# Flamingo two-layer block on one core: order of the second attention's start and end, and the wait of the first down product

## Chip, cores and metric

One NeuronCore of a Trainium2 chip (trn2) runs the whole program in one launch. The metric is the device time of that launch in microseconds (us); the kernel before has a median of 1520.15 us over 3 runs (1519.91 to 1520.46).

## What is computed

The input x has 4 batches of 256 rows with 512 columns, 1024 rows in 8 tiles of 128. The context has 4 x 64 rows. Two layers follow one another, each an attention on the context and a feed-forward stage, all added to x through a gate:

```python
x = x + tanh(g_xattn[0]) * L0_xattn(layernorm(x), ctx)      # 32 heads, 4 kv heads, keys = context + x itself
x = x + tanh(g_ffn[0])   * L0_ffn(layernorm(x))             # silu(gate) * up, 1376 wide, scales ag, au, ad
x = x + tanh(g_xattn[1]) * L1_xattn(layernorm(x), ctx)      # 32 heads, 8 kv heads, rms norm of q and k
x = x + tanh(g_ffn[1])   * L1_ffn(layernorm(x))             # silu(gate) * up, 1792 wide
# L1_xattn: q = rms(h @ Wq.T) * qnorm; k = rms(ctx @ Wk.T) * knorm; v = ctx @ Wv.T
#           out = softmax(q @ k.T / sqrt(128) + mask) @ v @ Wo.T
```

All of it is fp32. The kernel keeps that precision by splitting each operand into a high part (`_hi`) and a remainder (`_lo`) and multiplying hi x hi, hi x lo and lo x hi.

## The kernel before, in words

The whole program is written as one list of instructions per engine, by hand: TensorE (PE), VectorE (DVE), ScalarE (ACT), GpSimd (POOL) and SyncE (SP, which only issues the loads). The engines meet at semaphores alone; each works through its own list in order. So the order of the work around the change is simply the order of the calls in `pe_...`, `ac_...`, `ve_...` and `po_...`.

**The loop of the second attention.** The stage runs over 32 units: 8 kv heads by 4 batches, in pairs of kv heads `jj`, 8 units `i` each. A unit has 4 query heads for 256 rows of one batch. For a unit, PE makes the queries (`pe_q1`, 24 matmuls for each of 2 parts, banks `bank_a` and `bank_b`), the scores together with the squares of q (`pe_s1`, in `bank_s`), the transposed probabilities (`pe_p1T`, bank `t1_bank` = bank_t[0]), the values times the output weights (`pe_vw`, bank `w1_bank` = bank_t[1]) and the product of both (`pe_o1`, two row tiles, bank `o1_bank` = bank_t[2]). Units overlap: unit i is transposed and finished while the scores of i+2 and the queries of i+3 are made.

Each product in PSUM is taken out by two engines: ACT copies the high part (`ac_q1_hi`, `ac_vw`, `ac_p1T`), DVE subtracts it for the low part (`ve_q1`, `ve_vw`, `ve_p1T`). `ac_q1_twice` makes a doubled copy of the high queries. For the softmax ACT copies the correction part of the scores (`ac_cross`), DVE reduces the squares and adds (`ve_s1`, which ends with `q_var` in part 1), POOL takes the power -1/2 (`po_rms`) and multiplies and masks the logits (`po_log_rms`, `po_log_mask`), DVE takes the maximum (`ve_log_max`, tile mx), POOL subtracts it (`po_log_sub`), ACT takes the exponential (`ac_exp1`, tile prob), DVE sums and inverts (`ve_rec1`) and POOL normalizes (`po_norm1`). `ve_add1` adds the finished tile to x and frees `o1_bank` for the next one.

**Start of the stage (`pe_attn1`, `ac_attn1`, `ve_attn1`, `po_attn1`).** The last four row tiles of x still come out of the first feed-forward stage, so their layer norm runs here: statistics and `ln_out` on DVE (`ve_ln_stats`, `ve_ln_norm`), the power on POOL (`po_ln`), transposes on PE (`pe_ln`), `xT_hi` on ACT (`ac_ln`), `xT_lo` on DVE (`ve_ln_lo`). These calls stand between those of units 0 to 2. The first iteration of the loop follows.

**End of the stage (`pe_tail1`, `pe_tail1_ffn` and their counterparts).** The last units are interleaved with the layer norm of the first four row tiles of x, and with the first halves of the gate and up products of the second feed-forward stage. `pe_gu_gate_hi` makes the gate product's high part for 256 columns, `pe_gu_rest` the up product's high part and then the low parts of both. `ac_gu` copies the fp16 weights of a chunk to `gu_hi`. The banks of the first chunk are `bank_a` and `bank_b`; the layer norm's transposes of tiles 0 and 1 had used `bank_b` and `bank_s[0]`.

**The feed-forward stage (`pe_ffn`).** Per chunk of 128 inner columns: gate and up products, silu on ACT, h on DVE, its split, and the down product (`pe_down`), which adds into four banks, one per row tile `q`. For the second feed-forward stage these banks are bank_t[0], bank_t[1], bank_t[2] and `bank_o`; the third is the bank that the last `pe_o1` of the attention had used. Before, `x_done` (a wait until the last `ve_add1` is done) stands ahead of the whole first down product.

## Time and profile before

| | us |
|---|---|
| median of 3 runs | 1520.15 |
| the profiled execution | 1519.7 |
| its span in the trace | 1517.5 |
| PE busy | 1503.8 (99%) |
| DVE busy | 1055.1 (70%) |
| ACT busy | 800.9 (53%) |
| POOL busy | 517.5 (34%) |

The span is the time from the first to the last recorded instruction. The busy time of an engine is the sum in which at least one of its instructions runs. A row of a timeline gives the start, the duration, the engine, the source line, the operation, the tiles (written <- read), and in brackets how long the engine had been idle and what ended that; several equal instructions in a row are drawn together (xN). Matmuls are pipelined: a row of 0.28 us can be followed by the next one 0.12 us after its start. DVE and ACT also take up the next instruction up to 0.1 us ahead of the recorded end of the one before. The granted clock of PE is 1.00 throughout both stretches that the change touches.

### The profile page before, as it was taken

Reading aid. Unit: us, or ns where it says so; the run is one execution under the profiler, and the core shown is the slowest. Engines: PE = TensorE matmul, PEld = TensorE weight load, DVE = VectorE, ACT = ScalarE, POOL = GpSimd, SP = SyncE. Lnnn points to the kernel's source line nnn. Section 1 sums busy time; section 2 is a strip of 40 time slices with the busy share of each in tenths; the row PEclk is TensorE's granted clock in tenths of the full one; section 3 lists DMA queues with packets and bytes.
Section 4 is the critical chain, followed back from the end, with each engine's and each line's share of the span. In section 5 each row is a group of like instructions: output and inputs, shape, how many; then the busy total and the mean of one; then the engine's idle time right before and its main releaser. Section 6 shows DMA issues by size and latency. Waiting matters only on the chain.

```text
span 1517.5 us, 23309 instructions
## 1 busy us (share of the span) xinstructions
PE 1503.8 (99%) x8624; PEld 1325.0 (87%) x8624; DVE 1055.1 (70%) x2268; ACT 800.9 (53%) x1622; POOL 517.5 (34%) x397
## 2 busy tenths in 40 slices
PE   9999999999999999999999999999999999999999
PEld 8888888888888888888888889899999999988887
DVE  4787778876788677888841516888888888884233
ACT  6554455544455454545543334656656665665443
POOL 4121111211112111111254445767766775640000
PEclk9999999999999999999999999999999999999999
DMA  5000100001000000000033234111111210003332
GB/s 189 29 15 29 42 29 17 26 15 42 29 29 28 15 15 29 29 22 14 29 105 104 83 118 126 43 42 57 56 43 43 70 43 22 18 15 73 73 73 90
DMA packets 102488, 74.62 MB, mean 49 GB/s; under 512 B 33904, under 2 KB 89200, under 8 KB 102384
## 3 DMA queue, kind: packets, MB, share of 16 engines
q1 hardware_dynamic: 102384, 73.23, 16.4%
q8 instruction: 65, 1.06, 0.3%
q14 instruction: 39, 0.32, 0.1%
HBM read 71.12 MB, written 2.10 MB: 48 GB/s over the span
## 4 chain that ended last, share of the span: by engine, by line
PE 96%; DVE 2%; ACT 1%; POOL 0%; DMA 0%; issue 0%; SPq 0%; DVEq 0%; POOLq 0%; ACTq 0%
PE bank_a L517 20%; PE bank_s L517 9%; PE bank_b L517 8%; PE bank_s L562 7%; PE bank_t L1592 6%; PE bank_b L626 6%; PE bank_t L626 6%; PE bank_t L1222 5%; PE bank_t L517 4%; PE bank_s L1547 4%; PE bank_t L599 3%; PE bank_t L1581 3%; PE bank_s L613 2%; PE bank_s L610 2%; PE bank_s L611 2%; PE bank_s L599 2%
## 5 line engine op out<-in xcount | busy, mean ns | idle before, releaser
L1112 POOL TENSOR_TENSOR prob<-prob,ones 128x256 f32<-128x256 f32 x64 | 39.3, 614 | 579.9 <-ACT prob L831 579.9
L517 PE MATMUL bank_a<-xT_hi,wq_hi 128*128 128x256 f32 (+1 forms) x504 | 169.1, 335 | 0.9 <-DVE xT_lo L496 0.6
L517 PE MATMUL bank_a<-xT_hi,wq_lo 128*128 128x256 f32 (+1 forms) x504 | 168.9, 335 | 0.0
L517 PE MATMUL bank_a<-xT_lo,wq_hi 128*128 128x256 f32 (+1 forms) x504 | 168.8, 335 | 0.0
L957 DVE TENSOR_REDUCE nmax<-bank_s 128x1 f32<-128x320 f32 x256 | 115.5, 485 | 71.2 <-PE bank_s L562 71.2
L831 ACT ACTIVATE prob<-bank_s,nmax 128x320 f32<-128x320 f32 x256 | 133.9, 535 | 27.2 <-DVE nmax L957 27.2
L886 ACT ACTIVATE oT_hi<-bank_s 128x512 fp32r<-128x512 f32 x62 | 37.1, 598 | 142.9 <-PE bank_s L613 142.9
L517 PEld LDWEIGHTS bank_a<-xT_hi,wq_hi 128*128 128x128 f32 x504 | 95.4, 189 | 13.3 <-DVE xT_lo L496 1.1
L517 PEld LDWEIGHTS bank_a<-xT_lo,wq_hi 128*128 128x128 f32 x504 | 95.4, 189 | 11.1
L517 PEld LDWEIGHTS bank_a<-xT_hi,wq_lo 128*128 128x128 f32 x504 | 95.4, 189 | 9.7
L985 DVE SCALAR_TENSOR_TENSOR x_sb<-bank_b,gain,x_sb 128x512 f32<-128x512 f32 x128 | 94.9, 741 | 0.4 <-PE bank_b L626 0.3
L985 DVE SCALAR_TENSOR_TENSOR x_sb<-bank_t,gain,x_sb 128x512 f32<-128x512 f32 x128 | 94.8, 741 | 0.0
L1964 DVE TENSOR_TENSOR vw_lo<-bank_t,vw_hi 64x512 fp32r<-64x512 f32 x128 | 87.5, 684 | 2.0
L517 PE MATMUL bank_s<-xT_lo,gu_hi 128*128 128x512 f32 (+1 forms) x224 | 86.0, 385 | 0.0
L517 PE MATMUL bank_s<-xT_hi,gu_hi 128*128 128x512 f32 (+1 forms) x224 | 86.0, 385 | 0.0
L1322 ACT ACTIVATE h_hi<-h 128x512 fp32r<-128x512 f32 x49 | 31.0, 632 | 102.3 <-DVE h L1372 51.2
L1000 DVE TENSOR_TENSOR oT_lo<-bank_s,oT_hi 128x512 fp32r<-128x512 f32 x62 | 42.9, 691 | 60.5 <-ACT oT_hi L886 60.5
L1750 ACT ACTIVATE vw_hi<-bank_t 64x512 fp32r<-64x512 f32 x128 | 75.7, 592 | 14.2 <-PE bank_t L1581 12.0
L1085 POOL TENSOR_TENSOR gu_lo<-stage,gu_hi 128x1024 fp32r<-128x1024 f32 x22 | 52.8, 2400 | 88.7 <-ACT gu_hi L1299 88.7
L992 DVE TENSOR_TENSOR pT_lo<-bank_t,pT_hi 128x512 fp32r<-128x512 f32 x124 | 80.0, 686 | 1.9
L882 ACT ACTIVATE pT_hi<-bank_s 128x512 fp32r<-128x512 f32 x62 | 37.1, 598 | 83.1 <-PE bank_s L599 83.1
L1085 POOL TENSOR_TENSOR wq_lo<-stage,wq_hi 128x1024 fp32r<-128x1024 f32 x32 | 77.0, 2406 | 8.9 <-ACT wq_hi L807 8.7
(339 smaller groups left out, 4878.7 us busy)
## 6 DMA issues: line engine op xcount, KB each, us to landing
stage<-in_wq SPq DMA_DIRECT2D x16, 512.0 KB, 3.9
stage<-in_wo SPq DMA_DIRECT2D x16, 512.0 KB, 3.5
stage<-in_wq1T SPq DMA_DIRECT2D x16, 512.0 KB, 3.7
stage<-in_wo1T SPq DMA_DIRECT2D x16, 512.0 KB, 3.7
stage<-in_wg0T SPq DMA_DIRECT2D x22, 256.0 KB, 3.0
stage<-in_wu0T SPq DMA_DIRECT2D x22, 256.0 KB, 3.4
stage<-in_wd0T SPq DMA_DIRECT2D x22, 256.0 KB, 3.5
stage<-in_wg1T SPq DMA_DIRECT2D x28, 128.0 KB, 2.4
```

Of the source, the lines that this page charges most:

```text
L517: mm = pe.matmul(out_ap, a(c), b(c), start=first and c == chunks[0] and n == 0, stop=last and c == chunks[-1] and n == len(passes) - 1)
L562: mm = pe.matmul(bank_s[j % 2][:, 0:KVL0], q[:, s, q0:q0 + P], kk[:, b, :], start=n == 0, stop=n == 2)
L599: mm = pe.transpose(pT_bank_of(i, step, last)[:, j * P:(j + 1) * P], pT_chunk(i, j, c), ident[:, :])
L626: mm = pe.matmul(wo_bank[c][:, :], o[:, q0:q0 + P], w[:, par, hh, :], start=n == 0, stop=n == 2)
L831: ac.activation(prob[:, i % 2, j, 0:KVL0], bank_s[j % 2][:, 0:KVL0], ACT.Exp, bias=nmax[:, j:j + 1], accum_out=rsum[:, i % 2, j:j + 1]).th ...
L957: ve.tensor_reduce(nmax[:, j:j + 1], bank_s[j % 2][:, 0:KVL0], AX_X, ALU.max, negate=True).then_inc(a_max, 1)
L985: ve.scalar_tensor_tensor(out=x_sb[:, t, :], in0=wo_bank[c][:, :], scalar=gain[:, i % 2, j:j + 1], in1=x_sb[:, t, :], op0=ALU.mult, op1=AL ...
L992: ve.tensor_tensor(pT_lo[:, c, :], bank[:, :], f32(pT_hi[:, c, :]), ALU.subtract).then_inc(a_tlo, 1)
L1085: po.tensor_tensor(dst, src, f32(hi), ALU.subtract).then_inc(done, 1)
L1222: mm = pe.matmul(ffn_acc[n][q][:, :], t[h][:, par, q * P:(q + 1) * P], t[w][:, par, :], start=f == 0 and k == 0, stop=f == nf - 1 and k == ...
L1592: mm = pe.matmul(o1_bank[:, :], p[:, hp, c * P:(c + 1) * P], w[:, i // 2 % 2, i % 2, hp, :], start=hp == 0 and k == 0, stop=hp == 1 and k ...
L1964: ve.tensor_tensor(vw_lo[rows, a, b, c, :], w1_bank[rows, :], f32(vw_hi[rows, a, b, c, :]), ALU.subtract).then_inc(b_wlo, 1)
```

## The change

Names are as above. The change has four parts.

1. **Start.** On DVE the maximum of unit 0 goes behind the layer norm of the last two tiles, the low part of the queries goes ahead of the sum of unit 0, the low part of those last two tiles goes ahead of the scores of unit 1, and the low part of the queries of unit 2 goes ahead of the last `ve_vw`. In the first iteration DVE does `ve_p1T` and the first half of `ve_s1` before the maximum of unit 1. POOL takes the power for the layer norm ahead of the subtraction. PE makes the second part of the queries of unit 2 ahead of the last `pe_vw`, and waits for the last low tile only ahead of the queries of unit 3. ACT does the two copies of the layer norm before the doubled copy, and takes the exponential of unit 0 after the last two of those copies; a new exponential of one column into a new tile `exp_first` stands where that of unit 0 stood.
2. **End.** PE makes the last `pe_vw` ahead of the gate product; ACT copies the second chunk's weights ahead of the last `ac_vw`; DVE does the second half of the scores of unit 7 ahead of the addition to x of unit 5's second tile.
3. **`pe_gu_rest`.** The up product's high part waits for one low tile less than before; the low parts wait for both.
4. **`pe_down`.** For chunk 0 the wait `x_done` now stands ahead of the row tile whose bank it protects: the first in the first feed-forward stage (as before), the third in the second one.

```diff
--- before.py
+++ after.py
@@ -88,6 +88,7 @@
         ln_rstd = sb(ctx, "ln_rstd", [P, NT])
         ln_bias = sb(ctx, "ln_bias", [P, NT])
         neg_half = sb(ctx, "neg_half", [P, NT])
+        exp_first = sb(ctx, "exp_first", [P, 1])
         ones = sb(ctx, "ones", [P, 1])
         neg_one = sb(ctx, "neg_one", [P, 2])
         eps = sb(ctx, "eps", [P, 2])
@@ -1200,8 +1201,9 @@
 
         def pe_gu_rest(pe, n, m, ms, c0, lo_done):
             t, cols = ffn_t[n], slice(c0, c0 + SEQ)
+            pe.wait_ge(l_lo, lo_done - 1)
+            pe_gu_hi(pe, n, ms, 1, c0)
             pe.wait_ge(l_lo, lo_done)
-            pe_gu_hi(pe, n, ms, 1, c0)
             for w, banks, done in ((0, ffn_g[n], F[n]["gate"]), (1, ffn_u[n], F[n]["up"])):
                 for c in range(KC):
                     mm = pe.matmul(banks[ms % 2][:, cols], t["gu_hi"][:, ms % 2, w, c, :], xT_lo[:, c, cols],
@@ -1209,7 +1211,7 @@
                 if c0:
                     mm.then_inc(done, 1)
 
-        def pe_down(pe, n, m, ms):
+        def pe_down(pe, n, m, ms, x_done, x_bank):
             nf, t, s = NFS[n], ffn_t[n], F[n]
             par, f, half = ms % 2, ms % nf, ms // nf
             pe.wait_ge(s["h_lo"], m + 1)
@@ -1218,6 +1220,8 @@
             for q in range(4):
                 if f == 0 and half == 1:
                     pe.wait_ge(s["x"], q + 1)
+                if ms == 0 and ffn_acc[n][q] is x_bank:
+                    x_done(pe)
                 for k, (h, w) in enumerate(passes):
                     mm = pe.matmul(ffn_acc[n][q][:, :], t[h][:, par, q * P:(q + 1) * P], t[w][:, par, :],
                                    start=f == 0 and k == 0, stop=f == nf - 1 and k == len(passes) - 1)
@@ -1277,14 +1281,12 @@
                 if finish:
                     pe.wait_ge(F[n]["h_lo"], m + 1)
                     pe_ln(pe, *finish, (ffn_g[n][ms % 2], ffn_u[n][ms % 2]))
-                if ms == 0:
-                    x_done(pe)
                 if n == 0 and ms == 2 * NF0 - 2:
                     pe.wait_ge(F[0]["h"], 2 * NF0 + 1)
                     pe_krow(pe, 0, kv1_bank)
                 if n == 0 and ms == 2 * NF0 - 1:
                     pe_v1(pe, 0, 0, bank_s[0])
-                pe_down(pe, n, m, ms)
+                pe_down(pe, n, m, ms, x_done, (bank_b, o1_bank)[n])
                 if finish:
                     pe.wait_ge(l_lo, NT * finish[0] + 2 * finish[1] + 2)
             steps(pe, NFS[n], step)
@@ -1620,6 +1622,8 @@
             if ahead2:
                 pe_s1(pe, jj, i + 2, 0)
                 pe_vw(pe, jj, i // 2 + 1, i % 2 * 2)
+            if jj == 0 and i == 0:
+                pe.wait_ge(l_lo, 3 * NT)
             if ahead3:
                 pe_q1(pe, jj, i + 3, 0)
             pe_o1(pe, jj, i, 0)
@@ -1664,9 +1668,9 @@
             pe_p1T(pe, jj, 6, True)
             pe.wait_ge(b_add, 2 * BATCH * KV1 - 1)
             pe_ln_tile(pe, 3, 1, ln3_banks[0][1])
+            pe_vw(pe, jj, 3, 3)
             pe.wait_ge(l_hi, x0)
             pe_gu_gate_hi(pe, 1, 0, 0, 0)
-            pe_vw(pe, jj, 3, 3)
             pe_gu_rest(pe, 1, 0, 0, 0, x0)
             pe.wait_ge(b_add, 2 * BATCH * KV1)
             pe_gu_half(pe, 1, 1, 1, 0, x0)
@@ -1709,9 +1713,9 @@
             pe_q1(pe, 0, 2, 0)
             pe_s1(pe, 0, 1, 1)
             pe_ln(pe, 2, 3, ln2_banks)
+            pe_q1(pe, 0, 2, 1)
             pe_vw(pe, 0, 0, 3)
-            pe_q1(pe, 0, 2, 1)
-            pe.wait_ge(l_lo, 3 * NT)
+            pe.wait_ge(l_lo, 3 * NT - 1)
             for jj in range(KV1 // 2 - 1):
                 for i in range(UNITS1):
                     pe_unit1(pe, jj, i, False)
@@ -1876,8 +1880,8 @@
             ac_ln_norm_tile(ac, 3, 1, 7)
             ac_ln(ac, 3, 0, ln3_banks[0])
             ac_p1T(ac, jj, 6)
+            ac_gu(ac, 1, 1, 1, 0, 0)
             ac_vw(ac, jj, 3, 3)
-            ac_gu(ac, 1, 1, 1, 0, 0)
             ac_ln_norm(ac, 3, 1, 8)
             ac_exp1(ac, jj, 7)
             ac_ln(ac, 3, 1, ln3_banks[1])
@@ -1895,16 +1899,19 @@
             ac_q1(ac, 0, 1, 0)
             ac_cross(ac, 0, 0, 1)
             ac_vw(ac, 0, 0, 1)
-            ac_q1(ac, 0, 1, 1)
+            ac_q1_hi(ac, 0, 1, 1)
             ac_ln(ac, 2, 2, ln2_banks)
+            ac_q1_twice(ac, 0, 1, 1)
             ac_cross(ac, 0, 1, 0, first=True)
             ac_vw(ac, 0, 0, 2)
-            ac_exp1(ac, 0, 0, first=True)
+            ac.wait_ge(s_half, 4)
+            ac.activation(exp_first[:, :], neg_half[:, 0:1], ACT.Exp)
             ac_q1(ac, 0, 2, 0)
             ac_cross(ac, 0, 1, 1)
             ac_ln(ac, 2, 3, ln2_banks)
+            ac_exp1(ac, 0, 0, first=True)
+            ac_q1(ac, 0, 2, 1)
             ac_vw(ac, 0, 0, 3)
-            ac_q1(ac, 0, 2, 1)
             for jj in range(KV1 // 2 - 1):
                 for i in range(UNITS1):
                     ac_unit1(ac, jj, i, False)
@@ -1996,11 +2003,17 @@
 
         def ve_unit1(ve, jj, i, last):
             ahead2, ahead3 = not (last and i + 2 >= UNITS1), not (last and i + 3 >= UNITS1)
-            if not (last and i + 1 >= UNITS1):
+            begin = jj == 0 and i == 0
+            if not begin:
                 ve_log_max(ve, jj, i + 1)
             ve_p1T(ve, jj, i)
+            if begin:
+                ve.wait_ge(b_var, 2)
             if ahead2:
                 ve_s1(ve, jj, i + 2, 0)
+            if begin:
+                ve_log_max(ve, jj, i + 1)
+            if ahead2:
                 ve_vw(ve, jj, i // 2 + 1, i % 2 * 2)
             if not (last and i + 1 >= UNITS1):
                 ve_rec1(ve, jj, i + 1)
@@ -2049,8 +2062,8 @@
             ve_add1(ve, jj, 5, 0)
             ve_rec1(ve, jj, 6)
             ve_vw(ve, jj, 3, 2)
+            ve_s1(ve, jj, 7, 1)
             ve_add1(ve, jj, 5, 1)
-            ve_s1(ve, jj, 7, 1)
             ve_ln_lo(ve, 3, 0, ln3_banks[0])
             ve_p1T(ve, jj, 6)
             ve_ln_stats(ve, 3, 1, x3)
@@ -2087,16 +2100,16 @@
             ve_q1(ve, 0, 1, 1)
             ve_ln_lo(ve, 2, 2, ln2_banks)
             ve_ln_stats(ve, 2, 3, lambda t: x_after[2](ve, t))
-            ve_log_max(ve, 0, 0)
             ve_s1(ve, 0, 1, 0)
             ve_ln_norm(ve, 2, 3)
+            ve_log_max(ve, 0, 0)
             ve_vw(ve, 0, 0, 2)
+            ve_q1(ve, 0, 2, 0)
             ve_rec1(ve, 0, 0)
-            ve_q1(ve, 0, 2, 0)
+            ve_ln_lo(ve, 2, 3, ln2_banks)
             ve_s1(ve, 0, 1, 1)
-            ve_ln_lo(ve, 2, 3, ln2_banks)
+            ve_q1(ve, 0, 2, 1)
             ve_vw(ve, 0, 0, 3)
-            ve_q1(ve, 0, 2, 1)
             for jj in range(KV1 // 2 - 1):
                 for i in range(UNITS1):
                     ve_unit1(ve, jj, i, False)
@@ -2195,8 +2208,8 @@
             po_rms(po, 0, 0)
             po_log_rms(po, 0, 0)
             po_log_mask(po, 0, 0)
+            po_ln(po, 2, 3)
             po_log_sub(po, 0, 0)
-            po_ln(po, 2, 3)
             po_norm1(po, 0, 0, first=True)
             po_rms(po, 0, 1)
             po_log_rms(po, 0, 1)
```

**DVE, first iteration of the second attention.** Tiles: q1T_lo, vw_lo, p1T_lo and xT_lo are low parts; bank_s,q_ss are the squares; logit the scores; mx the maximum. Before:

```order
L1923 TENSOR_TENSOR q1T_lo<-bank_a,kq 128x512
L1940 SCALAR_TENSOR_TENSOR bank_s,q_ss<-bank_s,ident 128x128 x4
L1943 TENSOR_TENSOR logit<-bank_s,logit 128x2x128
L1946 TENSOR_SCALAR q_var<-q_ss 128x8
L496 TENSOR_TENSOR xT_lo<-bank_t,xT_hi 128x4x128 x2
L1964 TENSOR_TENSOR vw_lo<-bank_t,vw_hi 64x512 x2
L1923 TENSOR_TENSOR q1T_lo<-bank_b,kq 128x512
L1951 TENSOR_REDUCE mx<-logit 128x8
L1929 TENSOR_TENSOR p1T_lo<-bank_t,p1T_hi 128x512
L1940 SCALAR_TENSOR_TENSOR bank_s,q_ss<-bank_s,ident 128x128 x4
L1943 TENSOR_TENSOR logit<-bank_s,logit 128x2x128
```

With the change:

```order
L497 TENSOR_TENSOR xT_lo<-bank_t,xT_hi 128x4x128 x2
L1947 SCALAR_TENSOR_TENSOR bank_s,q_ss<-bank_s,ident 128x128 x4
L1950 TENSOR_TENSOR logit<-bank_s,logit 128x2x128
L1953 TENSOR_SCALAR q_var<-q_ss 128x8
L1930 TENSOR_TENSOR q1T_lo<-bank_b,kq 128x512
L1971 TENSOR_TENSOR vw_lo<-bank_t,vw_hi 64x512 x2
L1936 TENSOR_TENSOR p1T_lo<-bank_t,p1T_hi 128x512
L1947 SCALAR_TENSOR_TENSOR bank_s,q_ss<-bank_s,ident 128x128 x4
L1950 TENSOR_TENSOR logit<-bank_s,logit 128x2x128
L1958 TENSOR_REDUCE mx<-logit 128x8
L1971 TENSOR_TENSOR vw_lo<-bank_t,vw_hi 64x512 x2
```

The two xT_lo rows stand ahead of the squares; the last q1T_lo stands ahead of vw_lo; and mx has moved behind p1T_lo and the next squares and logit.

**DVE, end of the second attention**, from the last vw_lo but one to the last. Before:

```order
L1964 TENSOR_TENSOR vw_lo<-bank_t,vw_hi 64x512 x2
L1970 SCALAR_TENSOR_TENSOR x_sb<-bank_t,tg,x_sb 128x512
L1940 SCALAR_TENSOR_TENSOR bank_s,q_ss<-bank_s,ident 128x128 x4
L1943 TENSOR_TENSOR logit<-bank_s,logit 128x2x128
L1946 TENSOR_SCALAR q_var<-q_ss 128x8
L496 TENSOR_TENSOR xT_lo<-bank_b,xT_hi 128x4x128
L496 TENSOR_TENSOR xT_lo<-bank_s,xT_hi 128x4x128
L1929 TENSOR_TENSOR p1T_lo<-bank_t,p1T_hi 128x512
L408 BN_STATS ln_stats<-x_sb 128x6 x2
L418 BN_AGGR ln_mv<-ln_stats 128x2 x2
L420 TENSOR_SCALAR ln_var<-ln_mv 128x2
L1964 TENSOR_TENSOR vw_lo<-bank_t,vw_hi 64x512 x2
```

With the change:

```order
L1971 TENSOR_TENSOR vw_lo<-bank_t,vw_hi 64x512 x2
L1947 SCALAR_TENSOR_TENSOR bank_s,q_ss<-bank_s,ident 128x128 x4
L1950 TENSOR_TENSOR logit<-bank_s,logit 128x2x128
L1953 TENSOR_SCALAR q_var<-q_ss 128x8
L1977 SCALAR_TENSOR_TENSOR x_sb<-bank_t,tg,x_sb 128x512
L497 TENSOR_TENSOR xT_lo<-bank_b,xT_hi 128x4x128
L497 TENSOR_TENSOR xT_lo<-bank_s,xT_hi 128x4x128
L1936 TENSOR_TENSOR p1T_lo<-bank_t,p1T_hi 128x512
L409 BN_STATS ln_stats<-x_sb 128x6 x2
L419 BN_AGGR ln_mv<-ln_stats 128x2 x2
L421 TENSOR_SCALAR ln_var<-ln_mv 128x2
L1971 TENSOR_TENSOR vw_lo<-bank_t,vw_hi 64x512 x2
```

Only the addition to x (x_sb) has moved, from ahead of the squares to behind q_var.

**PE, the last product of the second attention and the first down product** (bank_t <- wd_hi), with the semaphores waited for; b_acc counts the additions to x. Before:

```order
L1592 MATMUL bank_t<-vw_hi,wk_lo 128x512
L1222 MATMUL bank_t<-wd_hi,h_hi 128x512 [waits f1_wd_hi,f1_h_lo,b_acc]
L1222 MATMUL bank_t<-wd_hi,h_lo 128x512
L1222 MATMUL bank_t<-wd_hi,h_hi 128x512
L1222 MATMUL bank_t<-wd_hi,h_lo 128x512
L1222 MATMUL bank_t<-wd_hi,h_hi 128x512
L1222 MATMUL bank_t<-wd_hi,h_lo 128x512
L1222 MATMUL bank_s<-wd_hi,h_hi 128x512
L1222 MATMUL bank_s<-wd_hi,h_lo 128x512
```

With the change:

```order
L1594 MATMUL bank_t<-vw_hi,wk_lo 128x512
L1226 MATMUL bank_t<-wd_hi,h_hi 128x512 [waits f1_wd_hi,f1_h_lo]
L1226 MATMUL bank_t<-wd_hi,h_lo 128x512
L1226 MATMUL bank_t<-wd_hi,h_hi 128x512
L1226 MATMUL bank_t<-wd_hi,h_lo 128x512
L1226 MATMUL bank_t<-wd_hi,h_hi 128x512 [waits b_acc]
L1226 MATMUL bank_t<-wd_hi,h_lo 128x512
L1226 MATMUL bank_s<-wd_hi,h_hi 128x512
L1226 MATMUL bank_s<-wd_hi,h_lo 128x512
```

The wait for b_acc has moved from the first down matmul to the fifth.

## Rows read from the trace of the kernel before

**Rows 1.** Stretches of the run: us, busy of PE, PEld, DVE, ACT, POOL, then clock.
```profile
949.00:965.00 16.00, 13.95 (x104) 12.47 (x103) 14.84 (x42) 11.18 (x20) 8.83 (x9) 1.00 0.00 1
...
975.00:1328.00 353.00, 353.00 (x2513) 331.95 (x2513) 295.62 (x869) 217.06 (x383) 246.56 (x173) 1.00 0.15 45
...
1345.00:1355.00 10.00, 8.49 (x56) 6.89 (x55) 9.32 (x24) 6.50 (x11) 6.38 (x8) 1.00 0.12 26
```

**Rows 2.** Waits of PE, end of the second attention.
```profile
PE bank_s L1193 <- issue: 0.7, 1, 0.7
```

**Rows 3.** Timeline of PE, start of the second attention: start, us, what.
```profile
951.46 0.39 PE L1581 MATMUL bank_t<-wo_hi,v_lo 128*128 128x512 f32 x1
...
952.49 0.38 PE L517 MATMUL bank_a<-xT_hi,wq_hi 128*128 128x256 f32 x1 [0.64 <-DVE xT_lo L496]
...
972.36 0.50 PE L1592 MATMUL bank_t<-vw_hi,p1T_hi 128*128 128x512 f32 x1 [1.07 <-DVE x_sb L1970]
```

**Rows 4.** Timeline of DVE, same stretch.
```profile
950.12 0.69 DVE L1923 TENSOR_TENSOR q1T_lo<-bank_b,kq 128x512 fp32r<-128x512 f32 x1
...
951.14 1.29 DVE L496 TENSOR_TENSOR xT_lo<-bank_t,xT_hi 128x512 fp32r<-128x512 f32 x2 [0.33 <-ACT xT_hi L486]
...
956.46 1.00 DVE L471 TENSOR_SCALAR ln_out<-x_sb,ln_mv,ln_rstd 128x512 f32<-128x512 f32 x2 [0.54 <-POOL ln_rstd L425]
...
961.66 0.16 DVE L1946 TENSOR_SCALAR q_var<-q_ss 128x8 f32<-128x8 f32 x1
...
966.08 0.69 DVE L1951 TENSOR_REDUCE mx<-logit 128x8 f32<-128x512 f32 x1 [1.02 <-POOL logit L2125]
...
967.28 0.29 DVE L1940 SCALAR_TENSOR_TENSOR bank_s<-bank_s,ident 128x128 f32<-128x128 f32 x1
...
968.57 1.40 DVE L1964 TENSOR_TENSOR vw_lo<-bank_t,vw_hi 64x512 fp32r<-64x512 f32 x2
...
971.56 0.74 DVE L1970 SCALAR_TENSOR_TENSOR x_sb<-bank_t,tg,x_sb 128x512 f32<-128x512 f32 x1
```

**Rows 5.** Timeline of ACT, the same stretch and the second feed-forward stage's start.
```profile
953.11 1.28 ACT L1770 ACT_TABLE_LOAD   x1
...
955.79 0.63 ACT L1770 ACTIVATE prob<-logit 128x512 f32<-128x512 f32 x1 [1.40 <-POOL logit L2129]
...
967.92 0.63 ACT L1770 ACTIVATE prob<-logit 128x512 f32<-128x512 f32 x1 [0.72 <-POOL logit L2129]
...
1360.24 1.28 ACT L1320 ACT_TABLE_LOAD   x1
...
1361.53 0.60 ACT L1320 ACTIVATE silu<-bank_a 128x512 f32<-128x512 f32 x1
```

**Rows 6.** Timeline of DVE and chain of waits, unit 1 of the loop.
```profile
984.18 0.74 DVE L1970 SCALAR_TENSOR_TENSOR x_sb<-bank_t,tg,x_sb 128x512 f32<-128x512 f32 x1
...
986.33 1.39 PE bank_t L1592 x6
```

**Rows 7.** Timeline of DVE, end of the second attention.
```profile
1346.11 0.75 DVE L1970 SCALAR_TENSOR_TENSOR x_sb<-bank_t,tg,x_sb 128x512 f32<-128x512 f32 x1
...
1351.46 0.99 DVE L420 TENSOR_SCALAR ln_var<-ln_mv 128x2 f32<-128x2 f32 x1
...
1352.36 1.40 DVE L1964 TENSOR_TENSOR vw_lo<-bank_t,vw_hi 64x512 fp32r<-64x512 f32 x2
...
1365.49 0.75 DVE L1970 SCALAR_TENSOR_TENSOR x_sb<-bank_t,tg,x_sb 128x512 f32<-128x512 f32 x1 [0.56 <-PE bank_t L1592]
```

**Rows 8.** Timeline of POOL, the same stretch.
```profile
1351.15 1.27 POOL L2125 TENSOR_TENSOR logit<-logit,mask_sb 128x512 f32<-128x512 f32 x1
```

**Rows 9.** Timeline of PE, the same stretch.
```profile
1353.87 0.47 PE L1592 MATMUL bank_t<-vw_hi,p1T_hi 128*128 128x512 f32 x1
...
1366.30 0.50 PE L1222 MATMUL bank_t<-wd_hi,h_hi 128*128 128x512 f32 x1 [0.84 <-DVE x_sb L1970]
```

**Rows 10.** Timelines of DVE and PE, second feed-forward stage, step 1.
```profile
1369.76 1.00 DVE L471 TENSOR_SCALAR ln_out<-x_sb,ln_mv,ln_rstd 128x512 f32<-128x512 f32 x2
...
1371.92 1.03 PE L477 MATMUL bank_s<-ident,ln_out 128*128 128x128 f32 x8
```

## The prediction, made before the change was run

> **What bounds the kernel now.** I read the table of engines first: PE is busy 1503.8 of 1517.5 us, so only PE's pauses can be won. The table by stretches then says where they are: none in the loop of the second attention, 353.00 us with PE busy 353.00 [rows 1]; but 16.00 - 13.95 = 2.05 us around the loop's entry and 1.51 us at its end. The timelines of PE add 1.07 us just behind the first stretch [rows 3] and 0.84 us ahead of the first down product [rows 9]. Together the recorded pauses of the stretches that the change touches are 5.5 us. A pause costs a little more than is recorded, as the matmul before it is drawn to the end of its pipeline: at the first one the starts are 952.49 - 951.46 = 1.03 us apart where 0.23 is usual (six matmuls of this size take 1.39, [rows 6]), so 0.80 is lost and 0.64 recorded [rows 3].
>
> What stands behind the pauses is DVE, not PE. In 949 to 965 DVE is busy 14.84 of 16 us [rows 1], and each of PE's pauses there ends with a DVE instruction. So a new order wins at the start only what it takes out of DVE's own idle time. That is the key to the sum.
>
> **The start: DVE's list from 951 to 972.** PE's last pause ends when `ve_add1` (start 971.56) has freed `o1_bank`; PE starts 0.80 later, at 972.36 [rows 3, 4]. I follow DVE up to that addition.
>
> From xT_lo (951.14) to the addition (971.56) it is 20.42 us. DVE idles twice, 0.54 us for POOL's power and 1.02 us for POOL's mask [rows 4]. It takes up an instruction 0.09 us ahead of the recorded end of the one before (1351.46 + 0.99 against 1352.36, [rows 7]), so start to start these idles are 0.63 and 1.11, and the work is 20.42 - 1.74 = 18.68 us. The new order holds the same work. It starts earlier: ACT now makes xT_hi ahead of the doubled copy, so xT_lo waits only for DVE itself, 950.12 + 0.69 - 0.09 = 950.72 [rows 4]. Without idle the addition would start at 950.72 + 18.68 = 969.40.
>
> Now the idle of the new order. The 0.54 goes: POOL's power stands ahead of the subtraction, and DVE has the scores of unit 1 to do meanwhile. The 1.02 shrinks: from q_var to mx POOL's chain takes 966.08 - 961.66 = 4.42 us [rows 4], and DVE now fills it with q_var 0.07, q1T_lo 0.60, vw_lo 1.43, p1T_lo 0.60 and the scores of unit 2 at 1.29 (968.57 - 967.28), 3.99 together; 0.43 is left. (mx and p1T_lo share the 1.20 between 966.08 and 967.28; vw_lo is its 1.40 and a hand-over of 0.03.) A new one appears: from the start of mx to the end of ACT's exponential it is 967.92 + 0.63 - 966.08 = 2.47 us [rows 4, 5], DVE has only mx and vw_lo to do, 2.03, and 0.03 of signal, so it idles 0.47. Addition: 969.40 + 0.43 + 0.47 = 970.30 instead of 971.56. **Start: -1.26 us.**
>
> PE's own moves there (queries ahead of `pe_vw`, the weaker wait for xT_lo) do not add to this. They let PE arrive early at products that then wait: q_var starts at 951.14 + 10.52 - 0.42 - 0.63 + 1.20 = 961.81 in place of 961.66 (one idle out, the xT_lo pair in), so the scores of unit 1 are added about 961.9 and the last vw_lo ends about 963.9. I expect a pause of about 1 us ahead of each of `pe_s1` of unit 2 and `pe_vw` behind it.
>
> The bounds: below zero it goes only if something new is late (rivals); above, all recorded pauses of the start, 2.05 + 1.07 = 3.12, and 0.16 more for each of the five, 3.9. I take 1.26, nearest to the rows of DVE.
>
> The new column `exp_first` costs nothing: it carries the load of the exponential's tables, 1.28 us at 953.11, which ran ahead of the old wait as well [rows 5]; the column itself has no row, is bounded by 0 and by the 0.63 of a full exponential, and ACT has the room, as the old exponential stood idle 1.40 us there. The new exponential comes later, as the maximum of unit 0 now follows the layer norm. From that mx to the end of its exponential I take the same 2.47 us; DVE meanwhile has mx 0.60, vw_lo 1.43 and q1T_lo 0.60, 2.63. The margin of 0.16, less what ACT's two copies for the layer norm take of it, is the thinnest of the start.
>
> **The loop.** PE enters it 1.26 us earlier, DVE by 0 to 1.26. The addition of unit 1 ends at 984.18 + 0.74 = 984.92 and PE asks for it at 986.33 [rows 6], a margin of 1.41; even if DVE gained nothing, 0.15 would be left. Later units have more, as DVE is busy only 295.62 of 353.00 us [rows 1]. Cost 0.
>
> **The end.** PE waits 0.7 us for weights [rows 2], and the new places of `pe_vw` and of ACT's weight copy take this away. But `pe_o1` of unit 6 (1353.87, [rows 9]) needs the last vw_lo, which starts 1352.36 and takes 1.40 [rows 7]. PE would be there 1.5 us earlier and stand. So this part is worth what vw_lo gains. The addition now behind the scores puts q_var 0.75 - 0.09 = 0.66 earlier [rows 7], and with it POOL's chain, whose mask ended at 1351.15 + 1.27 = 1352.42 [rows 8]. ln_var ran into it: 0.99 us where the like instruction q_var takes 0.16, ended at 1352.45 [rows 4, 7]. I read that as held by POOL until 1352.42. The Trainium skill (SBUF — State Buffer, section "Who interferes with whom") says it as a rule: the port pair that DVE and GpSimd share is an exclusive lock for a whole instruction; by that rule, the trace agrees. With the mask ending at 1351.76, vw_lo starts at 1351.70 and `pe_o1` at 1353.21. **-0.66 us**, and the additions, copies and the silu behind it follow at the same distance. Had the hold nothing to do with POOL, this term would be 0; were all 1.51 us [rows 1] won, it would be 1.51.
>
> **The first down product.** Four of its eight matmuls now run ahead of the wait: 4 x 0.23 = 0.92 us of the pause, which lasts 0.84 recorded and 1.00 start to start (1366.30, [rows 9]). The addition would end at 1365.49 + 0.75 - 0.66 = 1365.58 [rows 7], PE has issued four by 1366.30 - 1.00 - 0.66 + 0.92 = 1365.56. **-0.92 us.** Lower bound 0 if h_lo were late, upper 1.00.
>
> Late next would be the transposes in step 1 of that stage: DVE's ln_out ends at 1369.76 + 1.00 = 1370.76, PE comes at 1371.92 [rows 10]; PE comes 1.58 earlier, DVE 0.66, margin 0.24. Nothing is queued behind it that is not on time.
>
> `pe_gu_rest` in the first feed-forward stage: its waits are met already, PE has no recorded pause there, so 0. No DMA changes; the weights of chunk 2 are requested earlier, as ACT frees their predecessor.
>
> **Sum.** 1.26 + 0.66 + 0.92 = 2.84 us. The profiled execution took 1519.7 us, 0.45 below the median; it would take 1516.9, and the median 1520.15 - 2.84 = 1517.3. 0.2%, about what a measurement of this kernel can tell from no change, is 3.04 us: the forecast lies just inside.
>
> **Rivals.**
> - *The start gives nothing* (16%): the exponential of unit 0 is late by over a microsecond beyond its 0.16 us, and all of DVE's list moves with it, as sum, xT_lo, squares and q_var now stand in one line behind it. For it: the thin margin. Against: POOL and ACT are half idle there. Only the end remains: 1520.15 - 1.58 = 1518.6.
> - *The table load holds ACT longer* (4%): from the load to the exponential it was 955.79 - 953.11 = 2.68 us. Were this the load's own time, the queries' copy (ready about 955.25) would start 0.5 us late and the start shrink to about 0.7: 1517.9. Against: at the other load the silu starts at 1361.53, 1.29 behind 1360.24 [rows 5], and the profile names POOL for the 1.40. The Trainium skill (ScalarE: Activation LUTs, "What ACT_TABLE_LOAD costs") gives 2.66 us for each switch, load and drain; by that rule, the silu's rows disagree.
> - *The hold by POOL does not shrink* (10%): the end gives 0.92 alone: 1520.15 - 1.26 - 0.92 = 1518.0.
> - *More than forecast* (14%): DVE's list is looser than its start times and half of the start's 3.9 us above 1.26 is won too: 1517.3 - 1.3 = 1516.0.
> - *The loop becomes DVE's* (3%), the slower side: with PE ahead by 1.26 us the margin of 1.41 at unit 1 must hold 32 times. It decides from the point at which DVE's addition is over 0.1 us late in each unit; if it were late by 0.3 in 28 units, 8.4 us: 1525.7. Against: the 84% above.
> - The forecast has 53%: 1517.3, own range 1516.8 to 1517.9.
>
> That the parts do not do what they say is excluded by the engine lists.
>
> **Range and chances.** 1516.2 to 1518.8 holds the forecast, the rivals at 1517.9, 1518.0 and 1518.6 and the nearer half of the better one; left out are some 10 to 15%. Faster by over 0.2% (below 1517.1): two in five of the forecast's 53% and the 14%, 0.35. Slower 0.03. Same 0.62.
>
> **What would show it.** Right, if after the change PE's recorded pause at the down product is under 0.2 us; the last vw_lo starts 0.66 us closer to the xT_lo pair ahead of it; ln_var there is near 0.7 us shorter; at the start PE stands about 1 us ahead of `pe_s1` and of `pe_vw` in unit 0, and the span from xT_lo to the first addition falls from 20.42 to about 19.6. Wrong, if a pause appears in the loop, or the exponential of unit 0 ends after 958.5 by this trace's clock, or the sum of the start exceeds 2.

## The result, and the profile after

The changed kernel takes 1527.26 us (median of 5, 1527.05 to 1528.92) where the kernel before takes 1520.06 in the same comparison (1518.98 to 1520.46): ratio 1.0056, 95% interval 1.0045 to 1.0066. It is 7.2 us **slower**; the forecast was 1517.3, range 1516.2 to 1518.8. The start, the end and the down product do what was worked out, within 0.2 us each. The loss is elsewhere: in matmuls that the change does not touch.

The first look goes to the header and the table of engines of the changed kernel:

```profile
span 1525.0 us, 23311 instructions
...
PE 1513.7 (99%) x8624; PEld 1321.5 (87%) x8624; DVE 1054.4 (69%) x2268; ACT 800.3 (52%) x1623; POOL 516.5 (34%) x397
```

Before, PE was busy 1503.8 of 1517.5 us with the same 8624 matmuls. PE's idle time fell, from 13.7 to 11.3 us. But its busy time rose by 9.9 us. No wait can do that: single matmuls take longer. The waits of PE (engine, line, what it waited for: total, times, longest) hold no new large one:

```profile
PE bank_t L1583 <- DVE vw_lo L1971: 0.8, 1, 0.8
PE bank_t L1594 <- issue: 0.6, 1, 0.6
PE bank_s L1549 <- DVE logit L1950: 0.6, 1, 0.6
PE bank_t L1594 <- DVE x_sb L1977: 0.3, 1, 0.3
```

The 1.07 us ahead of the first o1 product [rows 3] is 0.3, the 0.84 ahead of the down product [rows 9] has no row. (Lines of the new kernel are 1 to 13 higher than before.)

Next the groups of PE's instructions with shapes kept apart (out<-in, partitions x elements, count, busy us, mean ns of one). Before:

```profile
L517 PE MATMUL bank_a<-xT_hi,wq_hi 128*128 128x512 f32 x248 | 96.7, 390 | 0.3 <-DVE qT_lo L967 0.2
...
L517 PE MATMUL bank_s<-xT_hi,gu_hi 128*128 128x512 f32 x216 | 84.0, 389 | 0.0
...
L517 PE MATMUL bank_a<-xT_hi,wq_lo 128*128 128x256 f32 x256 | 72.3, 283 | 0.0
...
L626 PE MATMUL bank_b<-wo_lo,oT_hi 128*128 128x512 f32 x128 | 50.5, 395 | 0.0
```

After:

```profile
L518 PE MATMUL bank_a<-xT_hi,wq_hi 128*128 128x512 f32 x248 | 98.4, 397 | 0.2 <-DVE qT_lo L968 0.2
...
L518 PE MATMUL bank_s<-xT_hi,gu_hi 128*128 128x512 f32 x216 | 85.4, 396 | 0.0
...
L518 PE MATMUL bank_a<-xT_hi,wq_lo 128*128 128x256 f32 x256 | 71.9, 281 | 0.0
...
L627 PE MATMUL bank_b<-wo_lo,oT_hi 128*128 128x512 f32 x128 | 50.5, 395 | 0.0
```

Products of x with 512 columns take 7 ns more, those of x with 256 columns (second attention) 2 ns less, those of wo, without x, the same 395. (Some others without x do get slower, see the last section.) The weight loads of these products take 188 ns, where they took 189 to 191. From start to start it is clearer still: in the first feed-forward stage 594 of 626 matmuls of before follow the last one by 226 or 227 ns, after the change most do by 231 to 235. The stretches say it in another way. Here 60 to 700 is the first attention, 780 to 920 the first feed-forward stage, 980 to 1300 the loop of the second attention. Before:

```profile
60.00:700.00 640.00, 639.81 (x3457) 557.88 (x3456) 500.39 (x878) 324.68 (x803) 110.54 (x89) 1.00 0.08 25
780.00:920.00 140.00, 140.00 (x627) 116.10 (x626) 38.30 (x60) 51.54 (x73) 65.46 (x38) 1.00 0.35 105
980.00:1300.00 320.00, 320.00 (x2272) 300.60 (x2271) 269.81 (x797) 199.49 (x352) 225.16 (x157) 1.00 0.16 47
```

After:

```profile
60.00:700.00 640.00, 639.82 (x3423) 552.22 (x3422) 494.04 (x869) 321.25 (x796) 107.36 (x87) 1.00 0.08 25
780.00:920.00 140.00, 140.00 (x618) 113.75 (x617) 39.48 (x62) 51.21 (x73) 61.47 (x36) 1.00 0.34 100
980.00:1300.00 320.00, 319.67 (x2290) 300.41 (x2289) 271.53 (x799) 199.99 (x353) 227.35 (x160) 1.00 0.16 50
```

PE is busy all of 140.00 us both times, at a granted clock of 1.00, and gets through 618 matmuls instead of 627. In the loop it is the other way, 2290 instead of 2272. The rows of the changed stretches answer to [rows 1]: 14.35 busy of 16 at the entry (13.95 before), no pause in the loop, 9.35 of 10 at the end (8.49).

```profile
959.00:975.00 16.00, 14.35 (x108) 12.88 (x107) 15.74 (x48) 12.51 (x23) 8.90 (x9) 1.00 0.00 1
985.00:1338.00 353.00, 353.00 (x2532) 332.19 (x2531) 299.14 (x881) 219.97 (x389) 246.90 (x174) 1.00 0.15 45
1355.20:1365.20 10.00, 9.35 (x65) 8.19 (x64) 8.11 (x17) 5.31 (x10) 5.54 (x8) 1.00 0.13 28
```

**A ledger by matmuls.** All kernels here run 8624 matmuls, so the nth can be compared with the nth. There is one trace of each kernel. I take the starts in the two traces, with matmul 100 as zero (the first 18 us differ from one execution to the next, more of that at the end), at six places. Each column is what a kernel gains (-) or loses (+) in that part against the kernel before, in us:

```
part (end, us before)   attention 1  ffn 1   entry   loop    end+down  ffn 2    sum
                        738.8        951.0   973.4   1339.5  1380.1    1513.0
the change              +7.56        +3.18   -1.41   -2.61   -1.41     +2.97    +8.29
```

With 0.80 us less in the first 18 us this is 7.49, the difference of the spans (1525.0 - 1517.5). Entry and end show a gain of 2.82 us, where 2.84 was forecast; net 11.1 us come on top in the four parts whose instructions are untouched.

**What all stages share** is a place in memory. The diff adds a tile, `exp_first`, between `neg_half` and `ones`. Tiles are laid out one behind the other in the order of their declarations. The built programs give these starts (bytes within a partition; last column, distance from xT_hi):

```
              before    the change   distance before   distance now
xT_hi          32896         32896
neg_half      103392        103392
exp_first          -        103424
wq_hi         108416        108448   75520 = 295*256   75552
gu0_hi        108416        108448   75520             75552
wq1_hi        165760        165792   132864 = 519*256  132896
```

The 4 bytes take a place of 32, and all tiles behind them move by 32 bytes; x's transposes stand still. The experiments start from there.

### The profile page after: what moved, and what is told of

Same layout as the page of the kernel before. It is cut to its first block, busy times and chain, and to the rows that moved or that the text cites. A ratio compares the mean times of both kernels' runs of the same rounds, so it can differ in the third digit from the quotient of the medians.

```text
span 1525.0 us, 23311 instructions
## 1 busy us (share of the span) xinstructions
PE 1513.7 (99%) x8624; PEld 1321.5 (87%) x8624; DVE 1054.4 (69%) x2268; ACT 800.3 (52%) x1623; POOL 516.5 (34%) x397
## 4 chain that ended last, share of the span: by engine, by line
PE 94%; DVE 3%; POOL 1%; ACT 1%; issue 1%; DMA 0%; DVEq 0%; POOLq 0%; ACTq 0%
PE bank_a L518 20%; PE bank_s L518 9%; PE bank_b L518 7%; PE bank_s L563 7%; PE bank_b L627 6%; PE bank_t L627 6%; PE bank_t L1594 5%; PE bank_t L1226 5%; PE bank_t L518 4%; PE bank_t L600 3%; PE bank_s L1549 3%; PE bank_t L1583 2%; PE bank_s L612 2%; PE bank_s L614 2%; PE bank_s L611 2%; PE bank_s L600 2%
## 5 line engine op out<-in xcount | busy, mean ns | idle before, releaser
L518 PEld LDWEIGHTS bank_a<-xT_hi,wq_lo 128*128 128x128 f32 x504 | 94.8, 188 | 11.4
```

The lines of the kernel that those rows point to most:

```text
L518: mm = pe.matmul(out_ap, a(c), b(c), start=first and c == chunks[0] and n == 0, stop=last and c == chunks[-1] and n == len(passes) - 1)
```

## The experiments

Theories: **A**, the move of the tiles slows PE; **B**, the new order or the longer instruction stream does; **C**, the exponential on `exp_first` or the new place of the table load does.

**e1: the kernel before with nothing but the unused tile.**

```diff
         neg_half = sb(ctx, "neg_half", [P, NT])
+        exp_first = sb(ctx, "exp_first", [P, 1])
```

> The kernel before with one line more: the tile exp_first, declared where the change declares it and used by nothing. In the built program every tile declared behind it stands 32 bytes further in each partition (the matrices of weights, keys, values and gates go from a start divisible by 64 to one that is not). Theory A, the shift of the tiles makes PE's 512 column matmuls slower (227 ns from start to start before, 231 to 235 after): the whole loss comes with this line, 7.2 us that the change lost and what its new order won, so 1527 to 1530 us, and PE busy about 1514 us. Theory B, the order of the instructions or the longer instruction stream of PE causes it: 1520.1, as before. Theory C, the exponential on exp_first or the place of the table load causes it: 1520.1 as well.

Measured: 1531.48 us (1530.31 to 1532.75), ratio 1.0080 (1.0067 to 1.0094), PE busy 1515.7 us.

**e2: the change with its tile declared last.**

```diff
-        exp_first = sb(ctx, "exp_first", [P, 1])
...
         rinv1 = sb(r1, "rinv1", [P, TB * GH1])
+        exp_first = sb(r1, "exp_first", [P, 1])
```

> The changed kernel with exp_first declared as the last tile of the second attention, so that no other tile moves from its place in the kernel before; all instructions and their order are those of the change. Theory A (shift of tiles): the loss goes and the new order shows what it is worth, 1517.3 us by the prediction's sum of 2.84 us, 1518.5 if the start gives nothing, 1516 if more. Theory B (order or length of the instruction stream): 1527.3, as the change. Theory C (the instruction on exp_first): 1527.3.

Measured: 1516.05 us (1515.67 to 1518.13) against 1518.86 for the kernel before on the same chip, ratio 0.9982 (0.9973 to 0.9991): 2.81 us faster, where the sum said 2.84.

**e3: the kernel before, the unused tile ahead of x_sb.** All tiles move by 32 bytes together.

```diff
+        exp_first = sb(ctx, "exp_first", [P, 1])
         x_sb = sb(ctx, "x_sb", [P, NT, DM])
```

> The kernel before with the unused tile of one column declared ahead of x_sb, so that all tiles move by 32 bytes together, x's transposes too. Theory A1, what counts is where a matmul's two operands stand to each other (the projections' moving xT_hi stood still while the stationary weights moved): 1520.1. Theory A2, what counts is the start of each tile by itself: the loss of the change or more, 1528 to 1545. Theory B: 1520.1, as here no instruction is added either.

Measured: 1518.85 us, ratio 1.0000 (0.9991 to 1.0009).

**e4: the change with a tile of 64 bytes in the same place.**

```diff
-        exp_first = sb(ctx, "exp_first", [P, 1])
+        exp_first = sb(ctx, "exp_first", [P, 16])
```

> The changed kernel with exp_first of 16 columns in place of 1 (one is written, as before), so that all tiles behind it move by 64 bytes instead of 32 and the matrices start at a multiple of 64 bytes again. Theory A with 64 bytes as the unit that counts: 1517.3 us, the same as with exp_first declared last. Theory A with a larger unit, or the mere distance to the other tiles: 1527. Theories B and C: 1527.3.

Measured: 1525.46 us, ratio 1.0039 (1.0025 to 1.0053).

The ledger of these four:

```
                  attention 1  ffn 1   entry   loop    end+down  ffn 2    sum
e1, tile alone    +7.62        +3.19   -0.01   -2.61   +0.15     +3.17    +11.50
e2, tile last     -0.08        -0.04   -1.47   -0.01   -1.48     -0.01    -3.09
e3, all moved     -0.06        -0.04    0.00   +0.01   -0.05     -0.03    -0.17
e4, 64 bytes      +6.68        +2.72   -1.21   -4.28   -1.39     +2.82    +5.34
```

One unused line brings the whole loss (e1), and taking the move away from the change brings the forecast (e2). e1 and e2 add up to the change within 0.2 us in every part: 7.62 - 0.08 is 7.54 (7.56 measured), -2.61 - 0.01 is -2.62 (-2.61). B and C are out: e1 has neither a new instruction nor a new order. e3 says that a tile's own address does not count; what counts is where the tiles behind the new one stand to those ahead of it. Ahead of it stand x's transposes, but also x itself, the identity and the stages of the loads, and no run moves one of these alone. That it is x's transposes is argued, from the matmuls that change their pace (products with x and the few behind them, last section) and from e11 below. e4 refutes my guess that 64 bytes is the unit.

**e5 to e8: 128, 256, 96 and 192 bytes** (32, 64, 24 and 48 columns in the line of e4).

> The changed kernel with exp_first of 32 columns, so that all tiles behind it stand 128 bytes further than in the kernel before. In that kernel xT_hi and wq_hi are 75520 bytes apart, a multiple of 256. Theory P128, the distance counts by its rest to 128: 1516.1 us, as with exp_first declared last. Theory P256, by its rest to 256: slow, 1520 to 1527 us. In the second attention, where 32 bytes gave 2.6 us and 64 bytes 5.5 us back, a gain or a loss of its own, which the starts of PE's matmuls show.

> The changed kernel with exp_first of 64 columns, 256 bytes. Theories P128 and P256: 1516.1 us, each matmul at the pace of exp_first declared last. Theory of a larger period (512 bytes or the mere move away from the old place): slow, 1520 to 1527 us.

> The changed kernel with exp_first of 24 columns, 96 bytes. Theory P128: between the 32 and 64 byte runs, about 1526 us. Theory P256: anything slow, first attention and feed-forward stages at least 7 us over exp_first declared last. This is one point more of the pace by distance, stage by stage.

> The changed kernel with exp_first of 48 columns, 192 bytes. Theory P128: the same pace in every stage as with 64 bytes, 1525.5 us. Theory P256: another pace, 1518 to 1528 us.

Measured: 128 bytes 1529.17 us, ratio 1.0065 (1.0048 to 1.0082); 256 bytes 1516.98, ratio 0.9979 (0.9970 to 0.9989); 96 bytes 1528.85 and 192 bytes 1523.82 (one execution each). The ledger, now against e2, which has the same instructions; "shift" is the move against the kernel before, where the distance is a multiple of 256:

```
shift, bytes    attention 1  ffn 1   loop    ffn 2    sum of all
0    (e2)        0.00         0.00    0.00    0.00     0.00
32   (change)   +7.64        +3.22   -2.60   +2.98   +11.38
64   (e4)       +6.76        +2.76   -4.27   +2.83    +8.43
96   (e7)       +8.54        +3.53   -1.78   +2.67   +13.11
128  (e5)       +7.62        +3.37   -0.91   +2.60   +12.79
192  (e8)       +7.31        +1.96   -3.01   +1.72    +8.19
256  (e6)       +0.01        -0.03   +0.01   -0.03    -0.04
```

The pace comes back with 256 bytes and at no tried shift below it, in every stage, so the period is 256 (128 bytes and larger periods are refuted; P128 failed in e5, e7 and e8). Products with 512 columns want shift 0, those with 256 columns want 64 of the shifts tried. The number of columns, not the stage, makes this difference: the feed-forward weights are also multiplied with 256 columns of x, at the start and the end of the second stage, and there the starts are 119.8 ns apart in e2, 118.6 in the change and 116.9 in e4 (means of 86 intervals).

**e9: the end, the down product and `pe_gu_rest` alone**, the start as before, no tile.

```diff
+            pe_vw(pe, jj, 3, 3)
...
-            pe_vw(pe, jj, 3, 3)
...
-                if ms == 0:
-                    x_done(pe)
```

> The kernel before with the change's end, its down product and its pe_gu_rest, the start as before, and no exp_first, so that no tile moves. By the prediction's terms: end 0.66 and down product 0.92, 1.58 us under the kernel before and 1.26 us over the whole change with its tile last (measured 2.81 under the kernel before). In the starts of PE's matmuls: no gain up to unit 1 of the second attention, 0.6 by the last o1 products, 0.9 more by the down product. Rival, the end works only on top of the early start (PE's margin in the loop): under 1 us.

Measured: 1518.76 us, ratio 0.9994 (0.9986 to 1.0003), which tells it neither from no change nor from 1.58. The ledger does: 0.00 up to the loop's end, -1.54 at end and down product (-0.60 to the last o1 products, -0.94 behind them), -1.65 in all. So the end does not need the early start.

**e10: the change without the exponential on `exp_first`**, no tile.

```diff
-            ac.activation(exp_first[:, :], neg_half[:, 0:1], ACT.Exp)
```

> The changed kernel without the exponential on exp_first and without its tile (nothing moves). The table load then stands ahead of the first real exponential, which comes later than before. By the prediction's reading (load 1.29 us, 0.16 us of margin behind the maximum of unit 0): the start loses about 1.1 us, so 1517.2 us where exp_first declared last gave 1516.05. Rival, the load fits into ACT's idle time: no difference, 1516.1. It tells whether the instruction was worth having at all.

Measured: 1517.26 us, ratio 0.9988 (0.9979 to 0.9997). In the ledger the entry gains 0.03 instead of 1.47: the whole start goes, not 1.1 of it. ACT's timeline in e10, and DVE's and PE's rows behind it (start, us, what, idle before and its releaser):

```profile
956.56 1.28 ACT L1773 ACT_TABLE_LOAD   x1
957.86 0.63 ACT L1773 ACTIVATE prob<-logit 128x512 f32<-128x512 f32 x1
```

```profile
958.52 0.69 DVE L1961 TENSOR_REDUCE sum<-prob 128x8 f32<-128x512 f32 x1 [1.34 <-ACT prob L1773]
```

```profile
960.71 0.63 PE L1566 MATMUL bank_t<-ident,prob1n 128*128 128x128 f32 x4 [1.36 <-DVE xT_lo L496]
```

The load now stands in front of the real exponential, DVE waits 1.34 us for it, and PE 1.36 for DVE. The exponential follows the load's start by 1.30 us. The Trainium skill (ScalarE: Activation LUTs, "What ACT_TABLE_LOAD costs") gives about 2.66 us for a switch, of which the load itself about 1.28: the load's own part agrees with the row, the drain on top of it does not show here, as it did not at the silu [rows 5].

**e11: e2 with wq1_hi and wq1_lo moved by 64 bytes.** The tiles behind them move by 64 + 192 = 256 bytes, which by e6 keeps the pace.

```diff
+        sb(r1, "gap64", [P, 16])
         wq1_hi = sb(r1, "wq1_hi", [P, 2, KC, 2 * HD], F32R)
         wq1_lo = sb(r1, "wq1_lo", [P, 2, KC, 2 * HD], F32R)
+        sb(r1, "gap192", [P, 48])
```

> The changed kernel with exp_first declared last, and the second attention's query weights wq1_hi and wq1_lo alone moved by 64 bytes (an unused tile of 16 columns ahead of them, one of 48 behind them). Moving everything by 64 bytes made that attention's loop 4.3 us faster and all other stages slower. Theory A1, the distance of xT and the weights that are multiplied with it sets the pace: the loop gains 4.3 us, the other stages nothing, 1512 us. Rival, the gain came from another pair in the loop (logits, vw, o1) or from the common place: no gain, 1516.

Measured: 1511.53 us, ratio 0.9943 (0.9930 to 0.9956), 7.4 us faster than the kernel before and the fastest kernel here. (Of six executions one took 4327.09 us and the others 1510.40 to 1511.63; the cause of the one isn't known.) The loop gains 5.82 us, more than the 4.3 expected. The products on bank_a take 277 ns where 283 stood, those on bank_b 280:

```profile
L520 PE MATMUL bank_b<-xT_hi,wq_lo 128*128 128x256 f32 x256 | 71.6, 280 | 0.0
...
L520 PE MATMUL bank_a<-xT_hi,wq_lo 128*128 128x256 f32 x256 | 70.8, 277 | 0.0
```

So the place of this one pair changes the pace. But the distance to x does not fix it alone: in e4 these weights stand at the same distance from x as in e11, and the starts in the loop are 117.5 to 118.0 ns apart on bank_a and 115.6 to 115.9 on bank_b, where e11 has 113.3 to 113.4 and 116.4 to 117.0. The two kernels differ in the places of all other matrices. What else takes part was not tried.

**e12: the change with its tile behind `tgad`**, so that the small tiles stay and only the matrices move.

> The changed kernel with exp_first declared behind the last small tile, tgad, directly ahead of the matrices: ones, eps, gates, the mask and ad_row, which ACT, DVE and POOL read, stay where they were in the kernel before; the matrices move by 32 bytes as in the change. Theory A1: nothing but PE's operands counts, 1527.3 us. Rival, the small tiles count: 1516 to 1520.

Measured: 1527.17 us, ratio 1.0051 (1.0036 to 1.0065); ledger +8.30 against the change's +8.29. The small tiles count for nothing.

**e13, e14: only wq1_lo, only wq1_hi moved by 64 bytes.** In the trace of before, PE's timeline and that of its weight loads in the first feed-forward stage read:

```profile
819.63 0.39 PE L517 MATMUL bank_s<-xT_hi,gu_hi 128*128 128x512 f32 x1
819.86 0.39 PE L517 MATMUL bank_s<-xT_lo,gu_hi 128*128 128x512 f32 x1
```

```profile
819.86 0.19 PEld L517 LDWEIGHTS bank_s<-xT_hi,gu_lo 128*128 128x128 f32 x1
820.09 0.19 PEld L517 LDWEIGHTS bank_s<-xT_hi,gu_hi 128*128 128x128 f32 x1
```

The load of the next weights starts with the matmul before it. So either that pair collides, or a matmul's own two operands do.

```diff
         wq1_hi = sb(r1, "wq1_hi", [P, 2, KC, 2 * HD], F32R)
+        sb(r1, "gap64", [P, 16])
         wq1_lo = sb(r1, "wq1_lo", [P, 2, KC, 2 * HD], F32R)
+        sb(r1, "gap192", [P, 48])
```

This is e13; in e14 the gap of 64 bytes stands ahead of wq1_hi and that of 192 between the two, so wq1_lo moves by 256 bytes there. In both, the tiles behind the pair move by 256.

> As e11, but only wq1_lo is moved by 64 bytes (one weight load in three of these products); wq1_hi stays. In the loop of the second attention the three kinds of matmul follow one another every 119.4 to 119.7 ns on bank_a with nothing moved, every 113.3 to 113.4 with both moved. In the records each weight load starts 3 ns behind the start of the matmul before it, so it runs beside that matmul. Theory T1, a weight load collides with the stream of x of the matmul that runs meanwhile: the interval that shortens is the one from xT_lo*wq_hi to xT_hi*wq_lo, during which wq_lo is loaded; the interval from xT_hi*wq_lo to the next stays near 119.5. Theory T2, what counts is a matmul's own pair: the interval behind xT_hi*wq_lo shortens and the one ahead of it stays. Either way the loop gains about a third of e11's 5.8 us, some 2 us.

> As e11, but only wq1_hi is moved by 64 bytes (two weight loads in three); wq1_lo stays. Theory T1: the two intervals during which wq_hi is loaded shorten (from xT_hi*wq_lo to xT_hi*wq_hi, and from that to xT_lo*wq_hi), the one ahead of xT_hi*wq_lo stays. Theory T2: the two intervals behind the wq_hi matmuls shorten, the one behind xT_hi*wq_lo stays. The loop gains about two thirds of 5.8 us, some 4 us.

Measured (one execution each): 1513.70 and 1513.19 us; the loop gains 2.40 and 2.48 against the kernel before. The mean interval from one matmul's start to the next on bank_a in the loop, ns:

```
from -> to                         e2      e13 (lo)  e14 (hi)  e11 (both)
xT_lo*wq_hi -> xT_hi*wq_lo         119.4   117.4     117.7     113.4
xT_hi*wq_lo -> xT_hi*wq_hi         119.5   118.3     117.7     113.3
xT_hi*wq_hi -> xT_lo*wq_hi         119.7   118.2     117.0     113.4
```

Neither T1 nor T2 holds as it was put: all three intervals shorten in both runs. In e13 the interval in which wq_lo is loaded shortens most (2.0 against 1.2 and 1.5 ns; on bank_b 2.1 against 2.0 and 1.3), which leans to T1, but wq_lo is one load in three and gives as much as wq_hi's two, and the two runs together (4.9 us) stay under e11 (5.8). Which pair collides stays open, and the last section shows that the effect also reaches matmuls further behind.

## Why the prediction was wrong

The step that failed is the sentence **"The new column `exp_first` costs nothing"**. It priced the instruction (0.20 us, in idle time of ACT: right, and without it the start would give nothing, e10) and not the tile: that moves 32 bytes under every weight, and PE's products with x, with the few matmuls behind each of their groups, pay 11.4 us for it (ledger, the change against e2: 8.29 + 3.09 = 11.38). No rival held it either; the slower side had 3%, all on a wait in the loop. That rival's 1525.7 us lies near the measured 1527.3 by luck: with the change PE is busy 353.00 of 353.00 us in the loop, and the loop gains 2.61 us. The profile of before could not show the price, as it has only one distance in it, but the diff shows a tile put ahead of the matrices, and this alone called for a rival.

The rest, against e2, where no tile moves. Its clock stands 1.42 us later at the entry; these are its timelines of DVE, ACT and PE:

```profile
952.14 1.28 DVE L497 TENSOR_TENSOR xT_lo<-bank_t,xT_hi 128x512 fp32r<-128x512 f32 x2
...
967.45 0.69 DVE L1958 TENSOR_REDUCE mx<-logit 128x8 f32<-128x512 f32 x1 [0.32 <-POOL logit L2138]
...
969.95 0.69 DVE L1963 TENSOR_REDUCE sum<-prob 128x8 f32<-128x512 f32 x1 [0.51 <-ACT prob L1774]
...
971.52 0.74 DVE L1977 SCALAR_TENSOR_TENSOR x_sb<-bank_t,tg,x_sb 128x512 f32<-128x512 f32 x1
...
1351.46 0.34 DVE L421 TENSOR_SCALAR ln_var<-ln_mv 128x2 f32<-128x2 f32 x1
1351.71 1.40 DVE L1971 TENSOR_TENSOR vw_lo<-bank_t,vw_hi 64x512 fp32r<-64x512 f32 x2
```

```profile
955.82 0.20 ACT L1908 ACTIVATE exp_first<-neg_half 128x1 f32<-128x1 f32 x1
...
959.04 0.64 ACT L1774 ACTIVATE prob<-logit 128x512 f32<-128x512 f32 x1
```

```profile
972.31 0.50 PE L1594 MATMUL bank_t<-vw_hi,p1T_hi 128*128 128x512 f32 x1 [0.27 <-DVE x_sb L1977]
...
1365.33 0.40 PE L1226 MATMUL bank_t<-wd_hi,h_lo 128*128 128x512 f32 x1
1365.64 0.50 PE L1226 MATMUL bank_t<-wd_hi,h_hi 128*128 128x512 f32 x1
```

```profile
1350.49 1.29 POOL L2138 TENSOR_TENSOR logit<-logit,mask_sb 128x512 f32<-128x512 f32 x1
```

- *Start, -1.26 forecast, -1.47 measured.* xT_lo starts at 952.14 - 1.42 = 950.72, the very time worked out. From it to the addition it is 971.52 - 952.14 = 19.38 us, 19.58 forecast, 20.42 before. The remaining idles, counted as in the forecast, are 0.41 (0.43 forecast; recorded 0.32 and 0.09 of overlap) and 0.47 (0.47; mx and vw_lo start to start 2.03 of the 2.50 us from mx to sum). So the 0.20 lie almost wholly in hand-overs: from rinv to the next instruction DVE needs 0.12 where xT_lo follows (960.48 to 960.60) and 0.24 where q1T_lo followed before (959.53 to 959.77). The rest is spread over hand-overs of a few hundredths.
- *PE's pauses at the start*, "about 1 us" each: 0.6 at the scores of unit 2 and 0.8 at `pe_vw`, both there, both smaller.
- *The exponential of unit 0* ends at 959.68 - 1.42 = 958.26, ahead of the 958.5 that would have spoken against the step.
- *The loop, 0:* -0.01 us.
- *The end, -0.66 forecast, -0.60 measured.* ln_var takes 0.34 instead of 0.99 [rows 7] and ends at 1351.80, POOL's mask at 1350.49 + 1.29 = 1351.78. That is the hold read from [rows 7, 8], 0.65 us shorter. PE still records a pause of 0.60 us ahead of the o1 products of unit 6, as said.
- *The down product, -0.92 forecast, -0.88 measured.* The third tile's first matmul starts 0.31 us behind the one before it where 0.23 is usual: 0.08 are left of a pause of 1.00.
- *Sum:* 2.84 forecast, 2.96 in the ledger, 2.81 by the medians (e2). In the change as it stands the entry and the end gave 1.41 each.

## What to carry to other kernels

When a change is slower and its waits are not, compare PE's busy time, its count of matmuls in a fixed stretch and the mean of each shape before reading any timeline: here 389 against 396 ns said in one row what no wait could. A new tile is an edit to the address of every tile declared behind it; declare it last, or fill up to the old distance (256 bytes did it), and measure an unused tile by itself. And a layout that nobody chose may be worth more than the reordering: 64 bytes ahead of one pair of weights gave 5.8 us in the loop, all the rearranging 3.
